# Gated mixing of a four-layer graph stack: the weighting of the side branch on GpSimd ahead of the product, the product's weighting on VectorE

## The edit

The sum is reordered: `gate * f_hom + (1 - gate) * f_het` is no longer computed as `gate * (f_hom - f_het) + f_het`. POOL now makes the weight of the side branch from the tanh (0.5 - 0.5 tanh), multiplies `side` by it in place and turns the weight into the gate (1 minus it), all ahead of the product. DVE reads a product tile as product times norm times gate, and adds the weighted `side` of a pair itself. POOL's `mix` is gone. In layer 0 POOL finds the norms of all pairs first and prepares the gates after them. All waits on POOL's `mix` become waits on DVE's addition.

```diff
@@ DVE, read_last @@
+                if t % 2 == 0:
+                    dve.wait_ge(pool_gate.sem, pool_gate.at(step, u + 1))
                 nc.vector.scalar_tensor_tensor(mixed[:, u % 2, t % 2, :], source, norm_of(step, t),
-                                               side[:, t, :], ALU.mult, ALU.subtract).then_inc(dve_last.sem, 1)
+                                               gate[:, t, :], ALU.mult, ALU.mult).then_inc(dve_last.sem, 1)
+                if t % 2 == 1:
+                    dve.wait_ge(dve_last.sem, dve_last.at(step, t + 1))
+                    nc.vector.tensor_tensor(mixed[:, u % 2], mixed[:, u % 2], pair(side, u),
+                                            ALU.add).then_inc(dve_mix.sem, 1)
@@ POOL, gates and mix @@
             def gates(step, u):
                 pool.wait_ge(act_gate.sem, act_gate.at(step, 2 * u + 2))
                 pool.sem_inc(waits_apart, 1)
-                nc.gpsimd.tensor_scalar(pair(gate, u), pair(gate, u), 0.5, 0.5, ALU.mult,
+                nc.gpsimd.tensor_scalar(pair(gate, u), pair(gate, u), -0.5, 0.5, ALU.mult,
+                                        ALU.add).then_inc(pool_rest.sem, 1)
+                pool.wait_ge(pool_rest.sem, pool_rest.at(step, u + 1))
+                nc.gpsimd.tensor_tensor(pair(side, u), pair(side, u), pair(gate, u), ALU.mult).then_inc(pool_kept.sem, 1)
+                pool.wait_ge(pool_kept.sem, pool_kept.at(step, u + 1))
+                nc.gpsimd.tensor_scalar(pair(gate, u), pair(gate, u), -1.0, 1.0, ALU.mult,
                                         ALU.add).then_inc(pool_gate.sem, 1)
-
-
-            def mix(step, u):
-                pool.wait_ge(dve_last.sem, dve_last.at(step, 2 * u + 2))
-                pool.wait_ge(pool_gate.sem, pool_gate.at(step, u + 1))
-                nc.gpsimd.tensor_tensor(mixed[:, u % 2], mixed[:, u % 2], pair(gate, u),
-                                        ALU.mult).then_inc(pool_mul.sem, 1)
-                pool.wait_ge(pool_mul.sem, pool_mul.at(step, u + 1))
-                nc.gpsimd.tensor_tensor(mixed[:, u % 2], mixed[:, u % 2], pair(side, u), ALU.add).then_inc(pool_mix.sem, 1)
@@ POOL, order of a step @@
-                if before is not None and before.gated:
-                    mix(before, PAIRS - 1)
...
                 for u in range(PAIRS):
...
-                    if step.gated:
+                    if step.gated and step.layer:
                         gates(step, u)
-                    elif u in (1, 3) and before.layer != LAST:
+                    elif not step.gated and u in (1, 3) and before.layer != LAST:
                         inverse_deviation(before, 2 + u // 2)
...
+                if step.layer == 0:
+                    for u in range(PAIRS):
+                        gates(step, u)
                 if step.place == 1:
                     inverse_deviation(before, 2)
-                if step.gated:
-                    mix(step, 0)
...
-                if step.gated:
-                    mix(step, 1)
...
-                if step.gated:
-                    mix(step, 2)
@@ waits on mix, in ACT (exponential, side_free), DVE (logits, residual) and POOL (side_free) @@
-                pool_mix
+                dve_mix
```

More of the change, by code:

```diff
@@ L259, in gnn_stack @@
         dve_link = signal("dve_link", {CHAIN: 2 * T})
+        dve_mix = signal("dve_mix", gated(PAIRS))
         dve_last = signal("dve_last", every(T))
@@ L269, in gnn_stack @@
         pool_gate = signal("pool_gate", gated(PAIRS))
-        pool_mul = signal("pool_mul", gated(PAIRS))
-        pool_mix = signal("pool_mix", gated(PAIRS))
+        pool_rest = signal("pool_rest", gated(PAIRS))
+        pool_kept = signal("pool_kept", gated(PAIRS))
         pool_h = signal("pool_h", {CHAIN: PAIRS})
@@ L646, in exponential @@
             def exponential(step, u):
-                act.wait_ge(pool_mix.sem, pool_mix.at(step, u + 1))
+                act.wait_ge(dve_mix.sem, dve_mix.at(step, u + 1))
                 nc.scalar.activation(expo[:, u % 2], mixed[:, u % 2], ACT.Relu, scale=-1.0).then_inc(act_relu.sem, 1)
@@ L668, in side_free @@
                 if before.gated:
-                    act.wait_ge(pool_mix.sem, pool_mix.at(before, t // 2 + 1))
+                    act.wait_ge(dve_mix.sem, dve_mix.at(before, t // 2 + 1))
                 elif before.layer == CHAIN:
@@ L818, in logits @@
                 if t % 2 == 0 and step.gated_before():
-                    dve.wait_ge(pool_mix.sem, pool_mix.at(step.gated_before(), t // 2 + 1))
+                    dve.wait_ge(dve_mix.sem, dve_mix.at(step.gated_before(), t // 2 + 1))
                 nc.vector.tensor_tensor(gate[:, t, :], logit_bank(step, t), gate_bias[:, GATED.index(step.layer), :],
@@ L891, in residual @@
                 if step.gated:
-                    dve.wait_ge(pool_mix.sem, pool_mix.at(step, u + 1))
+                    dve.wait_ge(dve_mix.sem, dve_mix.at(step, u + 1))
                     nc.vector.scalar_tensor_tensor(to, mixed[:, u % 2], 0.0, x_pair, ALU.max,
@@ L1051, in side_free @@
                 if before.gated:
-                    pool.wait_ge(pool_mix.sem, pool_mix.at(before, u + 1))
+                    pool.wait_ge(dve_mix.sem, dve_mix.at(before, u + 1))
                 elif before.layer == CHAIN:
```

## The program it belongs to

```python
def gated_layer(x, adj, theta, W_h, W_t, b_t):          # layers 0 and 2
    norm = ((sum(abs(adj), -1) + 1e-06) ** -0.5)[..., None]   # layer 2: without abs
    f_hom = (x @ theta) * norm
    f_hom = (adj @ f_hom) * norm
    f_het = x @ W_h
    gate = sigmoid(x @ W_t + b_t)
    return elu(gate * f_hom + (1.0 - gate) * f_het)

x = layernorm(x + layer(x, adj, ...))                    # x: 16 graphs x 1024 nodes x 256
```

## Where the time went without the edit

| | us |
|---|---|
| median of three runs (lowest to highest) | 329.71 (329.18 to 329.77) |
| the profiled execution's own time | 329.78 |
| its span on the slowest core (325.1 to 328.0 over the cores) | 328.0 |
| PE busy | 301.7 (92%) |
| DVE busy | 218.7 (67%) |
| POOL busy | 156.6 (48%) |
| ACT busy | 153.3 (47%) |

### Profiler output for the unedited kernel

The page is one execution under the profiler, slowest core; times in us unless marked ns, Lnnn a source line. Parts: engine busy times, 40 slices in busy tenths (PEclk is TensorE's granted clock), DMA queues, the critical chain, the costliest instruction groups (busy, mean ns, idle before and its releaser), DMA issues.

```text
span 328.0 us, 6049 instructions; the slowest of 8 cores (325.1 to 328.0 us)
## 1 busy us (share of the span) xinstructions
PE 301.7 (92%) x2244; PEld 287.3 (88%) x2244; DVE 218.7 (67%) x465; ACT 153.3 (47%) x335; POOL 156.6 (48%) x246
## 2 busy tenths in 40 slices
PE   2699897899969999999999999999999998999992
PEld 1588796789969999999999999889988997999991
DVE  0678379877997765458764438673798559967452
ACT  2677369493554353114432202473458426443522
POOL 0248289864979800005850001353673366974632
PEclk9999999599997999999999999999999999999997
DMA  7999999961000000000000000000000000000131
GB/s 191 273 334 313 270 341 314 311 214 55 3 0 1 2 2 0 2 0 2 1 2 0 2 0 2 1 3 0 2 0 3 0 2 0 1 2 1 66 130 68
DMA packets 6848, 23.89 MB, mean 73 GB/s; under 512 B 672, under 2 KB 1056, under 8 KB 6560
## 3 DMA queue, kind: packets, MB, share of 16 engines
q1 hardware_dynamic: 4608, 15.08, 14.4%
q0 software_dynamic: 2208, 8.39, 8.7%
HBM read 21.37 MB, written 2.10 MB: 72 GB/s over the span
## 4 chain that ended last, share of the span: by engine, by line
PE 60%; DVE 16%; POOL 10%; issue 5%; DMA 4%; ACT 3%; SPq 2%; POOLq 0%; DVEq 0%
PE product_ps L525 40%; PE x_ps L458 7%; DMA stage_adj<-in_adj_rows 4%; DVE y L898 4%; PE product_ps L458 4%; PE product_ps L472 3%; DVE y L894 3%; PE logit_ps L472 2%; POOL side L1063 2%; PE turn_ps L415 2%; DVE mixed L869 1%; POOL side L1067 1%; POOL rstd L1043 1%; DVE xt_lo L813 1%; DVE stats L912 1%
## 5 line engine op out<-in xcount | busy, mean ns | idle before, releaser
L525 PE MATMUL product_ps<-f_hi,adj 128*128 128x256 f32 x768 | 189.6, 287 | 2.7 <-DVE gate L821 1.2
L525 PE MATMUL product_ps<-f_lo,adj 128*128 128x256 f32 x768 | 186.1, 283 | 0.0
L525 PEld LDWEIGHTS product_ps<-f_hi,adj 128*128 128x128 f32 x768 | 147.0, 191 | 4.7 <-DVE gate L821 1.6
L525 PEld LDWEIGHTS product_ps<-f_lo,adj 128*128 128x128 f32 x768 | 147.2, 192 | 0.0
L1039 POOL TENSOR_SCALAR rstd<-mean_var 128x2 f32<-128x2 f32 x32 | 7.7, 239 | 111.7 <-DVE mean_var L917 111.1
L657 ACT ACTIVATE x<-y,shift,rstd 128x256 f32<-128x256 f32 x63 | 34.2, 596 | 31.6 <-POOL shift L1045 31.6
L585 ACT ACTIVATE xt_hi<-turn_ps 128x512 fp32r<-128x512 f32 x32 | 18.9, 596 | 61.1 <-PE turn_ps L415 61.1
L828 DVE SCALAR_TENSOR_TENSOR f_lo<-product_ps,norms,f_hi 128x256 fp32r<-128x256 f32 x40 | 19.2, 479 | 27.5 <-ACT f_hi L741 25.8
L458 PE MATMUL x_ps<-w_hi,xt_hi 128*128 128x512 f32 (+1 forms) x80 | 30.0, 375 | 3.9 <-DVE w_lo L923 3.8
L741 ACT ACTIVATE f_hi<-product_ps,norms 128x256 fp32r<-128x256 f32 x32 | 14.5, 473 | 34.6 <-PE product_ps L525 34.6
L813 DVE TENSOR_TENSOR xt_lo<-turn_ps,xt_hi 128x512 fp32r<-128x512 f32 x32 | 21.8, 684 | 12.3 <-ACT xt_hi L585 12.3
(11 more groups left out here) (93 smaller groups left out, 526.7 us busy)
## 6 DMA issues: line engine op xcount, KB each, us to landing
stage_adj<-in_adj_rows SPq DMA_DIRECT2D x16, 512.0 KB, 10.6
adj<-in_adj_t POOLq DMA_DIRECT2D x8, 512.0 KB, 10.0
adj<-in_adj_t POOLq DMA_DIRECT2D x2, 2048.0 KB, 15.0
x<-in_x SPq DMA_DIRECT2D x4, 512.0 KB, 7.6
stage_adj<-in_weights SPq DMA_DIRECT2D x1, 1024.0 KB, 5.8
out<-x SPq DMA_DIRECT2D x1, 1024.0 KB, 4.2
out<-x SPq DMA_DIRECT2D x3, 256.0 KB, 2.3
gate<-in_weights SPq DMA_DIRECT2D x1, 512.0 KB, 7.7
```

What stands on the lines that cost most here:

```text
L525: last = nc.tensor.matmul(product_bank(step, stage, t), block, f, start=(m == 0 and part is f_hi), stop=(m == T - 1 and part is f_lo))
```

## Timing with the edit

Faster: a run takes 1.1% less time than it did.

| | before | changed |
|---|---|---|
| median time, four runs each (us) | 329.74 (329.18 to 331.52) | 325.90 (325.48 to 327.81) |
| ratio to before, 95% interval | | 0.9888 (0.9848 to 0.9927) |
| profiled span, slowest core (us) | 328.0 | 323.7 |
| spans over the cores (us) | 325.1 to 328.0 | 319.7 to 323.7 |
| DVE / POOL busy (us) | 218.7 / 156.6 | 219.6 / 144.0 |

The account below looks back on a forecast made before the run. The prediction took PE to bound the kernel, with gains where it waits for DVE's last product reads. Its terms, 1 + 2 + 0.5 + 1.9 + 1.5 + 0.8 - 0.7 = 7.0 us, gave 322.7 us, range 318.5 to 327.0.

Parts of the forecast that it names:

- the mechanism forecast: Gated product stages: without POOL's mixing operations beside them, DVE's residual operations fall from about 1.7 to 0.7 us.
- End of layer 0's first step: End of layer 0 slot 0: PE waits less for DVE's last product reads, a gain of 1 us.
- The clock: PE's clock falls after the two waits in layer 0; shorter waits should give back another 1.5 us.
- Layer 2: Ends of layer 2's product stages: shorter waits for DVE's last reads gain 0.5 us at slot 0, 1.9 at slot 1.
- Norms found first: Layer 0: norms found ahead of the gates let the first product start some 0.8 us sooner.
- GpSimd's longer gates in the weight stage: Weight stage: POOL has 9 us free of 17, three operations for four pairs add about 8; loss priced at 0.7.
- End of layer 0's second step: End of layer 0 slot 1: PE waits less for DVE's last product reads, a gain of 2 us.
- the 0.7 us set aside for contention: Weight stage: POOL's added gate operations hold up DVE's masks and residuals, a loss of 0.7 us.
- The rival named: Layer 0: product reads wait for late gates, PE stalls on full banks in both slots, 332 us; chance of slower 0.08.

## Review

### Why the prediction was right in direction and nearly twice too high in size

The main cause of the gain of 3.8 us: VectorE's residual operations no longer meet GpSimd's mixing operations, so VectorE reads the last product tiles of a gated stage sooner and TensorE pauses less. A run shows this for layer 2, where 2.5 of the 4.8 us lie that the cores gained on average. With GpSimd made to do two idle operations per pair there, and the mixing left on VectorE, the time went from 0.9888 to 1.0040 of the kernel before, by 5.0 us, and the residual operations went from 853 and 747 ns to 1479 and 991; in the kernel before they had taken 1231 and 1258. That was the mechanism forecast (1.7 us with a collision, 0.7 without). In layer 0 no run put the work on GpSimd back alone; its rows show the same, as the first four residual operations of the first step took 1.0, 1.7, 1.4 and 1.7 us before and 0.7 each after. The Trainium skill says in "SBUF — State Buffer", section "Who interferes with whom", that a VectorE instruction with two SBUF inputs contends with a GpSimd instruction that reads SBUF, and that the order in which they are issued decides which of the two blocks. The traces agree: 1.67 us for a residual operation that began while GpSimd was mixing, 0.69 without. Beside GpSimd's operations of 128x2 elements alone no such wait shows (0.68 to 0.70 us).

Point by point, with the means over the cores:

- End of layer 0's first step, forecast 1 us: 1.03 (19.75 to 18.72 us from slot 0's first product read to slot 1's first logits). Right.
- The clock, forecast 1.5 us: between 56 and 62 us it was 0.51 to 0.74 on every core before and 1.00 on every core after, TensorE's pause ahead of that fell from 3.1 us to between 1.4 and 1.6, and the stretch from slot 1's first logits to its first product read is 1.4 us shorter. The size was met, but by luck, as the clock did not set the length of that stretch. With only layer 0's order of norms and gates changed, and the mixing left on GpSimd, two of the eight cores kept the full clock behind the same pause, and the stretch still took 20.7 and 21.0 us there, against 20.7 to 21.3 on the six others. What the rows show in its place is a wait of ScalarE's: before the change it stood idle for 2.6 us until GpSimd had mixed the first slot's last pair, with the row sums and tile copies of the next product behind that in its queue, and on the two cores at full clock TensorE then waited 0.8 us for a tile that comes from ScalarE by way of VectorE. In the changed kernel ScalarE's wait is gone. That it is worth the 1.4 us is argued from the rows; no run took it away alone.
- Layer 2, forecast 0.5 and 1.9 us: 0.67 and 1.82. Right.
- Norms found first, forecast 0.8 us: 0.3 on average, which can't be told from the scatter of 3 us between cores. With this order alone, and the mixing left on GpSimd, the kernel took 329.33 us against 329.74, which is no difference. What the order does is protect the new split (longer gates on GpSimd, the mixing on VectorE): with the gates put back between the norms the changed kernel took 335.08 us against 331.41 for the kernel before beside it, 1.0% slower, because three operations of 1.3 to 1.5 us each stood ahead of the norms of the next pairs.
- GpSimd's longer gates in the weight stage, forecast at some 8 us more work and a loss of 0.7 us: in layer 2's first weight stage GpSimd was busy for 3.3 us more (7.97 to 11.27 of 17), the rest of the gates ran behind it, and TensorE was busy throughout.
- End of layer 0's second step, forecast 2 us: this is the step that failed. From slot 1's first product read to layer 1's first chain read the kernel took 27.33 us after 27.09, a loss of 0.2, and the chain's first product lost another 0.25.

The forecast counted only the collisions that went away in that step, and looked at the gates as work in a weight stage with room to spare. In layer 0's second step they are not in the weight stage. The norms of the last pair wait for the last adjacency rows (ScalarE's last sum of rows waited 1.34 us for that transfer on the slowest core) and were ready at 69.3 us on core 0, so the four gates ran from 70.5 to 83.1 us there, deep into the product stage that begins to be read at 77.9. There they did two things. They met VectorE's residuals (1.07, 1.09 and 1.67 us for three operations about the first reads, instead of some 0.7). And they stood in GpSimd's queue ahead of the inverse deviations of slot 0's third pair, whose statistics had been ready for 5.2 us: ScalarE sat idle for 10.66 us, where it had 4.21 before the change, with the next step's transposes behind that wait in its own queue, and VectorE waited 1.1 us for them. With nothing moved but the inverse deviations of the last two pairs, from behind the four gates to between them, the same stretch took 25.28 us. TensorE was rid of two waits of 0.8 us each by it, one for a bank that VectorE read late and one for a transposed tile, so both effects had a part. The 2 us were there to be had in that stretch, and the order of GpSimd's queue kept them back. In the whole time it is less sure: the ratios to the kernel before, 0.9888 and 0.9837, have intervals that overlap.

The eight cores gained 4.8 us on average where 7.0 were forecast. Two terms fell short: 2.5 us at the end of layer 0's second step with the chain behind it, and 0.5 us at the norms; the 0.7 us set aside for contention show in no other stretch. From 4.8 to the measured 3.8 there are two halves. The slowest core lies 2.0 us above the mean of the cores where it lay 1.6 above it before, so that its profiled span fell by 4.3 us; and that execution, at 325.48 us, was the fastest of the changed kernel's four. In the changed kernel layer 0's second step follows the arrival of the last rows: on each of the eight cores its first product read comes 9.10 to 9.12 us after the last norms, whenever those come, and ScalarE waits 0.7 to 1.5 us for the rows ahead of them. What a sooner arrival would give was not tried.

The rival named, reads that wait for gates prepared too late, did not come about in this form: VectorE waited for no gate on any core, and in the first step of layer 0 the four gates were done by 42.5 us on the slowest core, whose TensorE paused for no more than 0.32 us in that product stage. In the second step TensorE did stall for 0.8 us on a full bank, since VectorE came late from its lengthened residuals. And the late gates held up the deviations, which the forecast had not followed through the queue.

### What to carry to other kernels

Work moved to an engine that "has room" lands in that engine's queue: follow what stands behind it in program order, and whose queue stands behind that, not only the busy share of the stage. Moving an elementwise step off GpSimd can be worth more than its own time where VectorE works on two SBUF operands at the same moment. Place GpSimd's remaining work where VectorE reads PSUM or idles: with GpSimd made busy in layer 2, VectorE's reads of product tiles took 474 ns as against 475 while its residual operations grew. A term that comes out at its forecast size still needs its cause checked, as the clock's did here. Halves of a change can be worth nothing (layer 0's order of norms and gates) or less than nothing (the mixing moved without that order) alone, and a gain together.

### What the runs showed of the hardware that was not expected

The fall of TensorE's clock is no function of the pause alone. After the pause of about 3.1 us in layer 0 of the kernel before, all eight cores fell to between 0.51 and 0.74 for the stretch of 56 to 62 us; with the order of norms and gates alone changed, two of the seven cores with that pause did not fall. After the pause of 2.04 to 2.06 us at about 96 us four of the eight fell to 0.81 (from 94 to 103 us) and four stayed at 1.00. After the changed kernel's pauses of 1.4 to 1.6 us none fell, but with slot 0's deviations moved between the gates one core fell to 0.66 (from 41 to 46 us) after a wait of 1.62 us for the adjacency. A mean of 0.51 is a stretch nearly all at the lower of the two levels, 1.2 GHz.

What the fall costs is no constant either. The four cores of the kernel before that fell at about 96 us took 0.2 us longer to layer 1's first chain read than the four that did not. With GpSimd made busy in layer 2, six cores fell between 274 and 286 us; four of them took 34.6 us from layer 3's first product read to the last one, and the two that had not fallen 33.2.

A collision costs nearly what is left of GpSimd's operation. A VectorE operation of two 128x512 SBUF operands that was held up ended 0.53 to 0.56 us after GpSimd's, in every run here. Beside the mixing that made 1.67 us of 0.69, and beside an operation of 0.61 us on the gates 1.14 to 1.15. Beside GpSimd's inverse deviations of 128x2 elements alone it took 0.68 to 0.70 us (88 cases on the changed kernel's cores), no more than with GpSimd idle.
